# Two-layer attention and FP4 feed-forward on eight cores: idle products dropped, four weight chunks rounded late, slot sums in two banks, first weights copied before the moments

## The chip, the cores and the metric

The kernel runs on the eight cores of one Trainium2 chip, each with its own part of the tokens and no exchange between cores. The metric is device time in microseconds of the slowest core. TensorE has two clock levels, 1.2 and 2.4 GHz; the profile gives the granted clock as a share of the upper one.

## The reference, cut to what matters

Two batches of 2048 tokens with 256 channels pass a global attention layer (16 query heads of 16 channels, 4 key heads, keys and values through a 64-wide latent), a local attention layer with a window of 64, and a feed-forward block whose inputs and weights are rounded block by block to FP4.

```python
x = x + global_latent_attn(rmsnorm(x, norm1_w), g_wq, g_kv_down, g_k_up, g_v_up, g_wo)
x = x + local_gqa_attn(rmsnorm(x, norm2_w), l_wq, l_wk, l_wv, l_wo)
...
gate = fp4_linear(x, w_gate)
y = fp4_linear(x, w_up)
return fp4_linear(silu(gate) * y, w_down)
...
x = x + layernorm(attention(layernorm(x)))
x = x + layernorm(feed_forward(layernorm(x)))
```

`fp4_linear` rounds both operands: blocks of 16 along the last axis, scale = max|x| / 6, values rounded to eight levels. The attention is causal: in chunks of 256 tokens a core owns one early and one late chunk, and needs the keys and values of all tokens before them.

## The kernel before, in words

A core holds five tiles of 128 of its own tokens (two blocks of two tiles, and one tile with the 64 tokens ahead of each block, the halo) and 14 tiles of past tokens: eight fixed ones and three slots of two, which belong to one block or the other by core. The stages: fold the weights, with the layernorm's centring and the latent product folded in; project the own tiles; project the past tiles; 52 bursts of scores, exponentials and sums; the output product, the second layer's projection and its local bursts; then for four tiles the gate and up products, rounding, and the down product.

Every engine runs one list of steps. The table PLAN (line 69) gives each step a due time, written down beforehand by a planner from its own costs; `planned` sorts an engine's steps by it and issues them in that order. At run time nothing but this order and the semaphores counts. So a due time is no measured time, and a step that waits holds up all that stands behind it on its engine.

The steps that matter here:
- `fold` (TensorE): first eight idle products, then the fold and the centring of the first weights (L569, L574, L580). `take_w1` (VectorE, L1109) and `w1_copy` (ScalarE, L928 and L931) bring the results into w1; `qkv(0)` (L590) waits for all three. `moments` (L1118) takes layernorm statistics of token tiles, two at a time.
- `keep_busy` (L559) issues products of a constant tile that nobody reads. The table BUSY puts six groups of them behind 188 us in PLAN, each once a given count of sums has been taken; `qkv(0)`, `scores(0)`, `scores(1)` and `sums(0)` issue some too.
- `sums` (L723) adds the products of exponentials and values into one accumulator, bank 6. A chain is a run of bursts into it; when it ends, `take_own`, `take_past` (L1212) or `take_late` on VectorE moves it to SBUF and counts acc_free, and the next chain waits for that.
- `scores` (L655) go to banks 0 to 5 in pairs; `exps` (L982) on ScalarE reads them, two instructions for a burst.
- The FFN weights come in eight chunks. Each takes six steps of `round_weights` on VectorE (`fp4_step`, L219 to L229), three of `scale_weights` on GpSimd (L237, L238) and one transpose, `turn_weights` (L1289). `centre_down` (L1294, L1296) needs all eight.
- Bank 7 is shared by kv, turn_past, wo, turn_x1, qkv2, turn2, output, turn_z, gate_up, turn_h and down in the order of the list SHARED.

## Time and profile before

| | us |
|---|---|
| median of 3 runs (253.56 to 255.32) | 254.63 |
| the profiled execution | 254.36 |
| its span on core 0, the slowest | 252.8 |
| spans of the eight cores | 249.9 to 252.8 |

| engine, core 0 | busy us | share of the span |
|---|---|---|
| PE (TensorE) | 213.8 | 85% |
| DVE (VectorE) | 176.4 | 70% |
| ACT (ScalarE) | 152.2 | 60% |
| POOL (GpSimd) | 106.4 | 42% |

Spans start at a core's first instruction. A timeline row gives start, duration, engine, line, operation, what is written from what, the shapes and the count of instructions merged; in brackets stand the idle time before it and what ended it. One fp32 product has two records, so x4 on L559 are two idle products. Times of a merged row run from the start of its first to the end of its last instruction.

### The profile page before, as it was taken

The numbers are of one execution on the slowest core, as the hardware profiler recorded it, in microseconds if no ns is written. First come the engines' busy times: TensorE is split into PE (matmuls) and PEld (weight loads), VectorE is DVE, ScalarE is ACT, GpSimd is POOL, SyncE is SP. The second block draws the span as 40 slices with busy tenths as digits, with TensorE's granted clock in tenths as the row PEclk, the third lists the DMA queues.
The fourth block names the chain that finished last, engine by engine and source line by source line (L and its number), as shares of the span: only waits on it lengthen the run. The fifth ranks groups of instructions, "written<-read, shape, count | busy, mean of one in ns | idle before, by whom it ended". The sixth has DMA issues, their size and how long they took to land.

```text
span 252.8 us, 6246 instructions; the slowest of 8 cores (249.9 to 252.8 us)
## 1 busy us (share of the span) xinstructions
PE 213.8 (85%) x2030; PEld 122.0 (48%) x2030; DVE 176.4 (70%) x414; ACT 152.2 (60%) x279; POOL 106.4 (42%) x126
## 2 busy tenths in 40 slices
PE   6698789999876878999999899988997846989773
PEld 5456545646332334665543355443464333667552
DVE  3337888775999877789896854555676777458850
ACT  2118446885666776777898657988656626144331
POOL 3058562573899660355486102111321181423710
PEclk9959999999999999999999999999999999799998
DMA  5999203700000000000000000000000000000001
GB/s 121 269 331 307 80 0 117 241 1 3 0 3 0 3 1 4 0 5 0 3 3 3 0 4 3 0 3 1 3 0 1 3 1 0 0 23 0 1 23 41
DMA packets 4783, 10.10 MB, mean 40 GB/s; under 512 B 464, under 2 KB 2448, under 8 KB 4624
## 3 DMA queue, kind: packets, MB, share of 16 engines
q1 hardware_dynamic: 4336, 9.19, 11.8%
q10 hardware_dynamic: 416, 0.52, 0.9%
q8 instruction: 17, 0.28, 0.4%
q14 instruction: 14, 0.11, 0.1%
HBM read 9.18 MB, written 0.52 MB: 38 GB/s over the span
## 4 chain that ended last, share of the span: by engine, by line
PE 51%; issue 13%; DVE 12%; ACT 12%; POOL 6%; DMA 3%; SPq 1%; ACTq 1%; DVEq 1%; POOLq 0%
PE PS L655 16%; PE PS L723 11%; PE PS L904 5%; PE PS L873 5%; ACT probs L982 5%; PE PS L590 3%; DMA xb<-in_xb 3%; PE PS L820 2%; POOL ARENA L237 2%; PE PS L800 2%; PE PS L611 2%; PE PS L846 2%; POOL x L1486 2%; ACT ARENA L1041 1%; DVE SH L1212 1%
## 5 line engine op out<-in xcount | busy, mean ns | idle before, releaser
L982 ACT ACTIVATE probs<-PS 128x1024 f32<-128x1024 f32 (+1 forms) x104 | 97.3, 987 | 32.9 <-PE PS L655 32.4
L723 PE MATMUL PS<-probs,vals 128*32 128x512 f32 (+3 forms) x496 | 55.1, 532 | 6.1 <-DVE SB L1212 3.7
L237 POOL TENSOR_TENSOR ARENA<-ARENA 128x544 f32<-128x544 f32 (+3 forms) x30 | 38.1, 1269 | 48.3 <-DVE ARENA L229 46.0
L873 PE MATMUL PS<-ffT,ARENA 128*128 128x352 f32 x64 | 21.5, 470 | 3.9 <-DVE ARENA L1397 3.3
L655 PE MATMUL PS<-q,kpast 32*128 32x256 f32 (+1 forms) x384 | 23.0, 360 | 1.6 <-ACT probs L982 1.2
L723 PEld LDWEIGHTS PS<-probs,vals 128*32 128x32 f32 (+1 forms) x496 | 11.2, 107 | 24.4 <-issue 22.6
L655 PEld LDWEIGHTS PS<-q,kpast 32*128 32x128 f32 x384 | 16.0, 184 | 12.1 <-issue 11.9
L655 PE MATMUL PS<-qsel,kpast 32*128 32x256 f32 (+1 forms) x288 | 17.3, 360 | 2.8 <-ACT probs L982 2.7
L655 PEld LDWEIGHTS PS<-qsel,kpast 32*128 32x128 f32 x288 | 12.0, 184 | 14.3 <-issue 14.2
L559 PE MATMUL PS<-averages 128*128 128x128 f32 x114 | 16.5, 298 | 1.4 <-POOL eps L1460 1.4
L238 POOL TENSOR_TENSOR ARENA<-ARENA 128x544 f32<-128x544 f32 (+3 forms) x15 | 16.6, 1108 | 2.1
L873 PEld LDWEIGHTS PS<-ffT,ARENA 128*128 128x128 f32 x64 | 11.3, 189 | 12.0 <-issue 7.3
L559 PEld LDWEIGHTS PS<-averages 128*128 128x128 f32 x114 | 15.4, 211 | 2.8 <-issue 2.2
L904 PE MATMUL PS<-ffT,ARENA 128*128 128x256 f32 (+1 forms) x48 | 13.8, 436 | 2.3 <-ACT ARENA L1080 2.3
L225 DVE SCALAR_TENSOR_TENSOR ARENA<-ARENA 128x544 f32<-128x544 f32 (+3 forms) x17 | 13.6, 799 | 0.9
L219 DVE TENSOR_REDUCE ARENA<-ARENA 128x34 f32<-128x544 f32 (+3 forms) x17 | 11.0, 645 | 3.1 <-PE PS L611 2.3
L904 PEld LDWEIGHTS PS<-ffT,ARENA 128*128 128x128 f32 (+1 forms) x48 | 9.5, 213 | 5.6 <-issue 4.3
L1060 ACT ACTIVATE ARENA<-PS 128x176 f32<-128x176 f32 (+1 forms) x12 | 4.4, 363 | 12.7 <-PE PS L873 12.7
L1541 POOL TENSOR_SCALAR small<-small 128x1 f32<-128x1 f32 x5 | 1.0, 204 | 26.0 <-ACT unit L987 25.9
L590 PE MATMUL PS<-w,ARENA 128*128 128x384 f32 x20 | 9.4, 644 | 2.8 <-DVE w L1109 2.8
L1547 POOL TENSOR_TENSOR rot<-rot,rot_s 128x320 f32<-128x320 f32 x5 | 4.3, 862 | 16.6 <-DVE rot_s L522 16.6
L519 DVE TENSOR_TENSOR rot<-qkv_s,rope 128x320 f32<-128x320 f32 x10 | 4.9, 490 | 7.7 <-ACT qkv_s L935 4.1
(153 smaller groups left out, 378.8 us busy)
## 6 DMA issues: line engine op xcount, KB each, us to landing
ARENA<-in_xkT SPq DMA_DIRECT2D x3, 512.0 KB, 11.3
ARENA<-in_xk SPq DMA_DIRECT2D x3, 512.0 KB, 12.0
ARENA<-in_w_gu SPq DMA_DIRECT2D x1, 1408.0 KB, 8.1
ARENA<-in_w_dn SPq DMA_DIRECT2D x1, 768.0 KB, 9.9
xb<-in_xb SPq DMA_DIRECT2D x1, 640.0 KB, 7.4
out<-xb SPq DMA_DIRECT2D x4, 128.0 KB, 1.7
w<-in_l_wqkv SPq DMA_DIRECT2D x1, 384.0 KB, 12.4
w<-in_g_wq ACTq DMA_DIRECT2D x1, 256.0 KB, 3.9
```

Source lines behind the costliest of these rows:

```text
L219: return v.tensor_reduce(s[:, 0, 0:nb], blocks(src), AXIS_X, ALU.max, apply_absolute_value=True)
L225: return v.scalar_tensor_tensor(out=blocks(x), in0=blocks(src), scalar=PRED, in1=s[:, 2, 0:nb].unsqueeze(2).to_broadcast([P, nb, FB]), op0 ...
L237: return eng.tensor_tensor(x, m, x, ALU.subtract)
L238: return eng.tensor_tensor(blocks(dst), blocks(x), s[:, 1, 0:nb].unsqueeze(2).to_broadcast([P, nb, FB]), ALU.mult)
L559: pe.matmul(PS[:, bank, 0:P], averages[:], averages[:], start=True, stop=True)
L590: last = pe.matmul(PS[:, QKV_BANK[i], 0:QKVC], xbT[:, i, k, :], w1[:, k, :], start=(k == 0), stop=(k == DC - 1))
L611: last = pe.matmul(PS[:, PAST_BANK, P * j:P * j + P], xkT[:, k, P * (lo + j):P * (lo + j + 1)], w1[:, k, D:QKVC], start=(k == 0), stop=(k ...
L655: mm = lambda dst, lhs, rhs, start, stop=True: pe.matmul(dst, lhs, rhs, start=start, stop=stop, skip_group_check=True)
L723: return pe.matmul(dst, lhs, rhs, start=start, stop=stop, skip_group_check=True)
L873: last = pe.matmul(PS[:, bank, 0:2 * QUARTER], zT[i % 2][:, k, :], wgu[:, k, 2 * QUARTER * q:2 * QUARTER * (q + 1)], start=(k == 0), stop= ...
L904: last = pe.matmul(PS[:, DOWN_BANK[i], 0:D], fhT[i % 2][0:fw, k, :], wdn[0:fw, k, :], start=(k == 0), stop=(k == len(FC) - 1))
L982: act.activation(probs[:, n % PBUFS, 2 * side:2 * side + 2, 0:w], PS[:, b:b + 2, 0:w], ACT.Exp, scale=SCALE).then_inc(exp_done, 1)
```

## The change

In words:
- `take_w1` stands ahead of the first moments on VectorE; so does `w1_copy` in the table, where ScalarE's order of these stays. On GpSimd rot(0) goes ahead of the tokens' factor, and three of the values later. On ScalarE root(0) comes after the fourth `qkv_copy`, and exps(0) ahead of root(4) and q_copy(1). On TensorE scores(0) goes ahead of turn(1), with k_copies(0) early on VectorE.
- The six groups of BUSY go, thirty products. In the opening `keep_busy` is cut from 2 to 0 in qkv(0), from 8 to 5 in scores(0), from 4 to 0 in scores(1), and from 5 to 4 in sums(0). The eight in `fold` stay.
- The first two rounding steps come earlier. Steps 24 to 47 of `round_weights`, so chunks 4 to 7, stand behind the first two items of the second layer, which had been mixed with them; scale_weights(4) to (7) and turn_weights(4) to (7) follow, and `centre_down` stands between take_late(1) and take_late(2), no longer ahead of both.
- Six slot chains alternate between banks 6 and 7; a chain waits for the last take of its own bank. A chain in bank 7 first waits for the past keys' last copies, and wo(0) for the last chain there.
- Further neighbours are exchanged in the second layer and the first feed-forward tiles, kv(3), qkv2, turn2, output and turn_z among them, with SHARED to match. From gate_up(3) on, TensorE's order is that of before without the idle products.

The diff, with PLAN cut to the rows that tell of this:

```diff
 PLAN = dict(
-    moments=(9.37, 10.6, 12.19, 26.28, 28.59, 30.17, 31.76, 32.99, 35.19, 37.05),
-    w1_copy=(11.46, 11.92),
-    take_w1=(11.81,),
-    qkv=(11.85, 14.15, 15.46, 16.75, 18.06),
...
+    w1_copy=(8.14, 8.56),
+    take_w1=(8.14,),
+    qkv=(8.62, 10.08, 11.39, 12.68, 13.99),
+    moments=(9.37, 10.6, 12.98, 23.65, 26.61, 28.18, 29.77, 31.0, 33.2, 35.69),
...
-    busy=(189.269, 213.309, 219.919, 221.059, 229.399, 234.389),
...
+SUM_BANK = [7 if c in range(len(OWN_CHAINS) + 1, len(OWN_CHAINS) + 2 * SLOTS, 2) else 6 for c in range(len(CHAINS))]
+
+
+def bank_free(burst):
+
+    c = chain_of(burst)
+    return max([n + 1 for n in range(c) if SUM_BANK[n] == SUM_BANK[c]], default=0)
...
-BUSY = [(8, 19), (3, 20), (6, 20), (2, 20), (7, 20), (4, 20)]
...
-        acc = PS[:, 6, :]
+        def acc_of(burst):
+            return PS[:, SUM_BANK[chain_of(burst)], :]
...
             def qkv(i):
                 if i == 0:
-                    keep_busy(2, 4)
                     pe.wait_ge(w1_done, 3)
...
-                        keep_busy(8, 6)
+                        keep_busy(5, 6)
                         pe.wait_ge(masks_in, 16)
...
                         pe.wait_ge(own1["qkv_out"], 5)
-                        keep_busy(4, 4)
...
                 if m == 0:
-                    keep_busy(5, 6)
+                    keep_busy(4, 6)
...
                 if SUMS[m] in OPENING:
-                    after(pe, acc_free, chain_of(SUMS[m]))
+                    after(pe, acc_free, bank_free(SUMS[m]))
+                    if SUM_BANK[chain_of(SUMS[m])] == PAST_BANK:
+                        pe.wait_ge(past["k_out"], 2 * len(GROUPS))
+                acc = acc_of(SUMS[m])
...
                 if n == 0:
                     pe.wait_ge(late_in, 64)
+                    pe.wait_ge(acc_free, max(c + 1 for c in range(len(CHAINS)) if SUM_BANK[c] == MID_BANK[0]))
...
-            def busy(m):
-                count, taken_ = BUSY[m]
-                pe.wait_ge(acc_free, taken_)
-                keep_busy(count, 6)
-
...
                 count = len(OWN_CHAINS) + n + 1
                 v.wait_ge(pv_mm, summed(PAST_CHAINS[n]))
+
+                v.wait_ge(acc_free, count - 1)
+                acc = acc_of(PAST_CHAINS[n])
```

## Rows read from the trace of the kernel before

**Rows 1.** Spans and granted clock of the cores (the answer by cores)

```profile
core 0: 252.8 us, clock 0.976
```

**Rows 2.** Timeline, TensorE, core 0: the opening

```profile
7.17 1.99 PE L574 MATMUL PS<-w,x1T 128*128 128x256 f32 x8
...
13.21 9.43 PE L590 MATMUL PS<-w,ARENA 128*128 128x384 f32 x20 [2.77 <-DVE w L1109]
...
32.00 1.16 PE L559 MATMUL PS<-averages 128*128 128x128 f32 x8
```

**Rows 3.** Timeline, VectorE, core 0: the opening

```profile
10.65 0.75 DVE L1118 BATCH_NORM_STATS2 stats<-xb 128x6 f32<-128x256 f32 x2 [4.72 <-DMA xb<-in_xb]
...
12.53 0.42 DVE L1109 COPY w<-PS 128x256 f32<-128x256 f32 x1
```

**Rows 4.** Timeline, ScalarE, core 0: last weight copy, first and last exponentials

```profile
9.89 0.37 ACT L928 COPY w<-PS 128x256 f32<-128x256 f32 x1 [0.27 <-PE PS L580]
...
28.61 1.92 ACT L982 ACTIVATE probs<-PS 128x1024 f32<-128x1024 f32 x2
...
199.10 1.07 ACT L982 ACTIVATE probs<-PS 128x512 f32<-128x512 f32 x2
```

**Rows 5.** Stretches, TensorE: start:end length, busy (count), granted clock, DMA share, GB/s

```profile
13.00:18.00 5.00, 4.79 (x8) 0.50 1.02 331
...
213.00:221.00 8.00, 5.58 (x21) 0.79 0.00 0
...
223.00:228.00 5.00, 4.16 (x25) 1.00 0.09 30
...
core 2: us, PE busy (x), PEclk, DMA share, GB/s
...
200.00:210.00 10.00, 8.19 (x20) 0.66 0.00 1
```

**Rows 6.** Timeline, TensorE, core 2: the opening

```profile
8.09 3.18 PE L574 MATMUL PS<-w,x1T 128*128 128x256 f32 x8
...
12.63 6.69 PE L590 MATMUL PS<-w,ARENA 128*128 128x384 f32 x20
```

**Rows 7.** Timeline, ScalarE, core 2: a projection's copy, first and last exponentials

```profile
18.12 0.48 ACT L935 COPY qkv_s<-PS 128x384 f32<-128x384 f32 x1
...
25.81 1.92 ACT L982 ACTIVATE probs<-PS 128x1024 f32<-128x1024 f32 x2
...
196.16 1.06 ACT L982 ACTIVATE probs<-PS 128x512 f32<-128x512 f32 x2
```

**Rows 8.** Stretches, core 0: length, busy PE, PEld, DVE, ACT, POOL, clock, DMA

```profile
118.00:136.00 18.00, 17.43 (x171) 8.40 (x171) 16.30 (x36) 15.37 (x25) 11.35 (x12) 1.00 0.01 3
...
136.00:176.00 40.00, 36.74 (x399) 17.47 (x402) 22.25 (x55) 31.66 (x52) 8.41 (x10) 1.00 0.01 2
```

**Rows 9.** Waits, core 0, 60 to 112 us: us in total, times, longest

```profile
PE PS L723 <- DVE SB L1212: 3.7, 4, 1.1
```

**Rows 10.** Timeline, TensorE, core 0: the feed-forward end

```profile
216.58 4.71 PE L904 MATMUL PS<-ffT,ARENA 128*128 128x256 f32 x12 [0.43 <-ACT ARENA L1080]
...
223.69 1.50 PE L559 MATMUL PS<-averages 128*128 128x128 f32 x12
...
226.89 2.60 PE L873 MATMUL PS<-ffT,ARENA 128*128 128x352 f32 x8 [0.48 <-ACT ARENA L1052]
...
232.35 1.73 PE L559 MATMUL PS<-averages 128*128 128x128 f32 x14
...
234.89 3.02 PE L904 MATMUL PS<-ffT,ARENA 128*128 128x256 f32 x12 [0.81 <-ACT ARENA L1080]
...
238.55 1.06 PE L559 MATMUL PS<-averages 128*128 128x128 f32 x8
...
240.65 3.02 PE L904 MATMUL PS<-ffT,ARENA 128*128 128x256 f32 x12 [1.04 <-ACT ARENA L1080]
```

**Rows 11.** Timeline, VectorE, core 0: centre_down

```profile
141.20 1.75 DVE L1294 TENSOR_REDUCE down_sums<-ffT 128x6 f32<-128x1536 f32 x1
```

More of the change, by code:

```diff
@@ L83 @@
-    values=(15.05, 17.06, 19.06, 20.16, 23.16),
-    lengths=(16.05, 18.17, 18.67, 23.65, 24.16),
-    rot=(16.15, 18.15, 20.71, 22.25, 25.92),
-    root=(16.66, 18.83, 19.37, 24.26, 24.79),
-    unit_k=(17.61, 19.61, 21.7, 24.89, 26.91),
-    unit_q=(17.7, 20.33, 21.94, 25.82, 27.51),
-    turn=(19.35, 20.89, 25.07, 31.78, 35.8),
-    q_copy=(20.43, 21.8, 27.43, 33.99, 36.91),
-    k_copies=(22.4, 23.03, 27.97, 34.56, 38.62),
-    scores=(21.65, 28.67, 33.05, 36.58, 41.73, 45.39, 49.38, 52.6, 55.85, 61.95, 65.19, 68.55, 71.36, 73.78, 76.43, 78.85, 81.5,
-        83.92, 86.58, 89.01, 91.65, 95.29, 98.24, 101.47, 104.26, 107.63, 110.12, 113.54, 116.6, 120.15, 123.29, 126.01, 128.47,
-        131.79, 134.79, 137.31, 139.71, 142.65, 144.81, 147.91, 150.4, 152.84, 155.46, 158.91, 161.91, 165.13, 167.53, 170.15,
-        173.3, 177.28, 191.59, 195.63),
@@ L166 @@
[L166 to L175 removed]
+    centring=(3.11, 4.35),
@@ new lines @@
+    fold=(3.4, 8.04),
+    ones=(5.16, 7.86),
+    fold_copy=(6.13,),
+    w1_copy=(8.14, 8.56),
+    take_w1=(8.14,),
+    qkv=(8.62, 10.08, 11.39, 12.68, 13.99),
+    moments=(9.37, 10.6, 12.98, 23.65, 26.61, 28.18, 29.77, 31.0, 33.2, 35.69),
+    qkv_copy=(10.18, 11.49, 12.78, 14.09, 15.63),
+    square=(10.81, 12.12, 13.41, 15.15, 16.26),
+    rotate=(11.81, 14.52, 16.13, 18.29, 21.53),
+    rot=(13.08, 16.01, 17.46, 20.02, 23.12),
+    token_factor=(13.99, 27.92, 29.77, 32.32, 37.0),
+    lengths=(14.01, 17.27, 17.78, 21.02, 23.14),
@@ new lines @@
+    root=(14.62, 17.88, 18.42, 21.63, 24.27),
+    unit_q=(15.66, 20.1, 20.56, 22.68, 24.9),
+    unit_k=(16.92, 18.92, 19.47, 22.58, 24.9),
+    turn=(17.54, 21.81, 22.57, 29.41, 33.42),
+    values=(18.37, 20.93, 21.48, 22.03, 24.03),
+    q_copy=(18.95, 24.8, 25.22, 31.61, 34.53),
+    k_copies=(19.47, 25.36, 25.98, 32.58, 35.06),
+    scores=(19.04, 27.16, 30.67, 34.2, 38.25, 41.89, 45.88, 50.22, 54.74, 59.61, 62.83, 66.19, 68.61, 71.03, 73.46, 75.88, 78.3,
+        80.72, 83.15, 85.57, 87.99, 90.91, 94.23, 97.44, 100.23, 103.1, 106.76, 110.35, 113.41, 116.45, 118.85, 121.97, 124.69,
+        128.22, 130.63, 133.29, 135.81, 138.75, 140.91, 144.01, 146.01, 148.41, 151.18, 154.53, 157.63, 160.63, 163.73, 166.23,
+        168.86, 173.05, 188.59, 192.63),
@@ new lines @@
+    root2=(110.14, 114.37, 131.57, 157.87, 184.05),
+    unit_k2=(110.78, 115.0, 132.75, 158.5, 184.68),
+    unit_q2=(110.78, 115.11, 132.93, 159.02, 184.77),
+    turn2=(112.63, 115.67, 134.41, 159.85, 185.33),
+    q2_copy=(113.93, 117.03, 160.98, 186.53),
+    k2_copies=(114.47, 119.42, 134.81, 161.5, 187.9),
+    take_late=(138.7, 143.27, 149.41, 171.83, 178.99, 197.12),
+    centre_down=(145.75,),
+    window_quotients=(150.2, 151.72, 179.89, 199.61),
+    output=(156.75, 162.85, 181.45, 201.17),
@@ L176 @@
+    dequantise_h=(199.71, 213.59, 223.19, 228.85),
+    turn_h=(206.57, 208.89, 220.47, 223.83, 228.81, 229.81, 233.8, 235.37),
+    hT_copies=(208.15, 209.48, 222.22, 225.58, 229.89, 230.54, 234.87, 236.46),
+    down=(210.3, 226.39, 231.38, 236.38, 237.27),
+    root2f=(212.82, 228.89, 233.88, 238.9),
+    y=(213.93, 230.15, 234.97, 239.99),
+    dequantise_zv=(215.34,),
+    dequantise_hv=(232.38,),
+    last_chunk=(236.48,),
 )
@@ L1222, in take_late @@
                 v.wait_ge(pv_mm, summed(LATE_CHAINS[n]))
+                acc = acc_of(LATE_CHAINS[n])
                 if kind == "fixed":
```

159 lines of the change are left out of this document (67 added, 92 removed).

## The prediction

> **What bounds the kernel now.** I read the list of cores first: core 0 is the slowest, with a span of 252.8 us [rows 1]. The profiled execution took 254.36 us, so 1.56 lie around the span. The median of the three runs is 254.63, 0.27 above this execution.
>
> Next the timelines of core 0's opening, engine by engine, beside those of core 2. The reader is to see that TensorE waits for the folded weights: its first product of the projection starts at 13.21 behind VectorE's copy of 12.53, and that copy stands in VectorE's queue behind four tiles of moments, which wait for xb to land (10.65) [rows 2, 3]. The other two copies were done at 10.26 (9.89 + 0.37) [rows 4]. After the wait the clock is at the lower level: 0.50 from 13 to 18, that is 1.2 GHz [rows 5]. The five projections take 9.43 us, against 6.69 on core 2, which ran them at the upper level [rows 2, 6]. The first softmax exponentials start at 28.61 on core 0 and at 25.81 on core 2 [rows 4, 7].
>
> Then the far end of the same rows: the last exponentials start at 199.10 and 196.16 [rows 4, 7]. The 2.80 us between the two cores at the start are 2.94 at the end of the attention. So what the opening loses or wins is carried through 170 us of work, hardly changed. The queues are in a fixed order and every step hangs on the one before.
>
> Last the stretches and the waits. From 118 to 176 TensorE is busy 17.43 of 18 and 36.74 of 40 us [rows 8], and in 60 to 112 its sums wait 3.7 us for VectorE to empty the one accumulator [rows 9]. In the feed-forward end TensorE and its neighbours alternate: products, three short ScalarE steps, products. Five of the six late bursts of idle products lie in gaps from 215 on; three of them stand in the rows, at 223.69, 232.35 and 238.55 [rows 10]. They end before the work that follows could start, so they cost nothing themselves. A half clock does cost there: the same twelve products of the down projection take 4.71 at 216.58 and 3.02 at 234.89, a difference of 1.69 us, and granted clock over 213 to 221 was 0.79 [rows 5, 10].
>
> **The change part by part.**
>
> *First weights ahead of the moments.* take_w1 waits for the centring products, which end at 9.16 on core 0 (7.17 + 1.99) [rows 2]. Put first, it is done by about 9.7. The last of the three copies then is ScalarE's, done at 10.26 [rows 4], and the projection can start at about 10.5 (the start lags by 0.26: 12.53 + 0.42 to 13.21). That is 2.7 us earlier, and TensorE no longer idles before it. At the upper level the five take 6.69, not 9.43, another 2.74 us, so they end at 17.2 and not 22.6.
>
> Not all of it arrives. ScalarE's first root now stands behind the fourth projection's copy, VectorE's unit_q[0] waits for that root, and rotate, lengths and the second root queue behind it. For core 0 I count the first exponentials at 23.5, 5.1 us earlier.
>
> But core 0 isn't then the slowest. On core 2 the centring products took 3.18 us and ended at 11.27; behind them come the last fold product and its copy, and the projection started at 12.63 [rows 6]. There the moments held nothing back, and the move gives nothing (cores 4 and 5 repeat this). In core 2's times the new order goes: fourth copy 18.12 to 18.60 [rows 7], root to 19.3, unit_q to 19.7, a rotation and two lengths to 21.4, two roots to 22.3, q_copy and k_copies to 23.3, scores 23.5 to 25.2, exponentials at 25.4, where they stood at 25.81. The steps between are estimates, with the spacing of these engines' instructions on that core. Three of eight cores start so, hence I expect one in any execution, and the slowest core's gain is 28.61 - 25.4 = 3.2 us. The ends: 0.4 (if only core 2's own gain counted) and 5.1 (if no core starts like core 2). I take 3.2.
>
> *Fewer idle products in the opening.* The four products in front of scores(1) start at 32.00 and end at 33.16, so they delay work by about 1.1 us on core 0 [rows 2]. Without them scores(1) waits for the key copies instead: one root and two q_copies are now queued between the two exponentials. I count about the same distance as before, so 0. The bounds are a gain of 1.1, and a loss of 1.7 (the price of a half clock of the down products [rows 10]) if the clock falls for want of them.
>
> *Sums over two banks.* Slot chains alternate between banks 6 and 7, so a chain no longer waits for the take of the chain before. The row to gain from is 3.7 us in four waits [rows 9]. The last of the four isn't won: wo(0) now waits for the slots' last take in bank 7, with scores(22) queued behind it on TensorE. About 3.0 stay as the upper bound. The lower is 0: VectorE, which takes them, works through its queue in a fixed order, and a chain ahead of it only waits later. The new wait for the past keys' copies is for work two bursts old by then, and costs nothing.
>
> *Four weight chunks late.* 24 rounding steps and four transposes leave 92 to 141 us in part for later. No instruction is added or taken away, and no DMA moves except the FFN weights' load, which SP issues after the last statistics, and which comes earlier with the opening. VectorE is busy 16.30 of 18 us in 118 to 136 and 22.25 of 40 in 136 to 176 [rows 8]: the later stretch has room, the earlier little. What becomes late is centre_down. It now stands in front of the third take_late and the first window quotients; its first half took 1.75 us [rows 11] and the second is as wide, so up to 3.5 lost if that queue sets the end there. Banks and chunks together: between 3.0 gained and 3.5 lost. I take 0.5 gained, near the middle, since the two pull against each other on one engine.
>
> *No idle products behind the opening.* The thirty products go; 0 is gained directly. They covered gaps until the next work of 3.20 us (223.69 to 226.89, with one short transpose within), 2.54 (232.35 to 234.89) and 2.10 (238.55 to 240.65) [rows 10]. With the products in, no core's clock fell in any of these (core 0's 1.00 over 223 to 228 stands for them [rows 5]). Where such cover was thin or missing it did: in 213 to 221 on six cores (core 0's 0.79 stands for them) and in 200 to 210 on four (core 2, 0.66) [rows 5]. That is 10 falls in 16 chances, 0.6 for each gap. Three bared gaps make 1.9 falls on a core, and the slowest of eight has at least that: I take two. One costs 1.69 where all its time falls on products, and less where part falls on idle time; I take 1.5. Loss: 3.0 us. The ends: 0, and three at 1.69, or 5.1.
>
> The Trainium skill, "TensorE: Matmul & The Clock Gate", section "Loop structure matters more than you think", says that a long wait between bursts of matmuls sends the array back to its cold clock. By that rule taken strictly each bared gap falls, the tail's loss is the upper end, 5.1, and the time 256.0, inside the forecast's own range below; the trace agrees in part, with 10 of 16.
>
> *Sum.* 254.36 - 3.2 - 0.5 + 3.0 = 253.7; in terms of the median, 0.27 more: **253.9 us**, 0.3% under 254.63. A measurement of this kernel can tell about 1%, so 252.1 to 257.2 counts as no change.
>
> **The rivals.**
>
> *The clock holds.* Two of the three bared gaps are shorter than the opening's 2.77 us [rows 2], and products stand on both sides of each. For it: four of eight cores came through 200 to 210 at full clock. Against it: the six falls beside 215. The time: 254.63 - 3.2 - 0.5 = 250.9, 1.5% faster. With the middle's bound of 3.0 it would be 248.4.
>
> *The clock falls wherever products went.* The place is the three bared gaps and the first scores; the price is 1.69 each in the tail and 1.7 once in the opening: 254.63 - 3.7 + 5.1 + 1.7 = 257.7, 1.2% slower. It decides from the point where the slowest core has four new falls. For it: TensorE waited 2.77 us before 13.21 [rows 2] and ran at 0.50 behind it [rows 5], and a gap of 3.20 is longer. Against it: the gap at 238.55 is the shortest, and in 200 to 210 four of eight cores kept their clock with no idle products there.
>
> *The opening doesn't come earlier on the slowest core.* The projections still run at the lower level on some core, now for another reason, and its exponentials start near 28.5: 254.63 - 0.5 + 3.0 = 257.1, at the upper edge of no change. Against it: between 9.16 and 10.5 TensorE still has the last fold product to do, so its wait is short.
>
> **How the numbers follow.** The forecast 0.46, its own range 252.0 to 256.5; the clock holds 0.28; it falls everywhere 0.16; no gain in the opening 0.10. The range reaches from just under the first rival to the second, 250.6 to 257.6. Faster by over 1%: 0.28, and 0.04 for a forecast with the middle's gain. Slower by over 1%: 0.16, half of the 0.10, and 0.01 for the forecast's edge: 0.22. Within 1%: 0.46.
>
> **What would show it.** In the profile after: take_w1 ahead of the first moments, and the projection at about 10.5 on cores like 0, at 12.6 on cores like 2; first exponentials between 23.5 and 25.5 on all cores; the same lead, give or take 1.5 us, at the last exponentials; the waits of the sums on VectorE mostly gone; and in the last 40 us two or more stretches at 0.50 on the slowest core, with the twelve down products near 4.7 in one of them. I am wrong if the granted clock stays at 1.00 behind 222 us, if first exponentials on some core start after 27, or if the lead of the opening is lost or doubled before the last exponentials.

## The result and the profile after

The change makes the kernel slower: 262.0 us (median of four runs, 261.5 to 263.6) against 254.1 (four runs beside them), a ratio of 1.032 with an interval of 1.029 to 1.036. Forecast were 253.9 us and a range of 250.6 to 257.6. The profiled execution took 263.59 us, the longest of the four; its slowest core spans 261.9. In some executions part of the cores run at a granted clock of about 0.81 for a long stretch, whatever the kernel; ratios (but that of run 14) leave such executions out, and the means of runs 14 and 15 leave out such cores.

The list of cores of the changed kernel, beside [rows 1]. The granted clock is lower on seven of the eight cores than in the kernel before, where it was 0.970 to 0.993.

```profile
core 0: 257.2 us, clock 0.960
core 1: 253.8 us, clock 0.973
core 4: 261.9 us, clock 0.948
core 6: 256.1 us, clock 0.973
```

To see where the time went, I cut each core's span at the starts of six of the 52 exponentials in ScalarE's timeline (numbered from 0). Core 4's exponentials 0, 1, 8, 49, 50 and 51 stand here, to be read with [rows 4, 7].

```profile
26.24 1.92 ACT L987 ACTIVATE probs<-PS 128x1024 f32<-128x1024 f32 x2
...
33.82 1.94 ACT L987 ACTIVATE probs<-PS 128x1024 f32<-128x1024 f32 x2 [4.61 <-PE PS L661]
...
60.33 1.94 ACT L987 ACTIVATE probs<-PS 128x1024 f32<-128x1024 f32 x2 [0.60 <-PE PS L729]
...
179.79 1.08 ACT L987 ACTIVATE probs<-PS 128x512 f32<-128x512 f32 x2 [1.26 <-PE PS L661]
...
197.63 1.94 ACT L987 ACTIVATE probs<-PS 128x1024 f32<-128x1024 f32 x2 [1.53 <-PE PS L661]
...
201.10 1.09 ACT L987 ACTIVATE probs<-PS 128x512 f32<-128x512 f32 x2 [0.44 <-PE PS L661]
```

The means over the eight cores of the profiled executions, in us (start to 0 is from the span's start to exponentials 0, and so on):

| | to 0 | 0 to 1 | 1 to 8 | 8 to 25 | 25 to 49 | 49 to 50 | 50 to end | span |
|---|---|---|---|---|---|---|---|---|
| before | 26.98 | 5.76 | 26.77 | 50.34 | 69.18 | 14.81 | 57.62 | 251.45 |
| after | 25.96 | 7.32 | 26.60 | 48.33 | 71.11 | 16.67 | 62.48 | 258.48 |
| difference | -1.02 | +1.56 | -0.17 | -2.01 | +1.93 | +1.86 | +4.86 | +7.03 |

Three things are to be seen. The opening comes 1 us earlier and gives it back before exponentials 1. The attention gains 2 us where the sums had waited [rows 9], and gives it back behind that. The feed-forward end loses 4.9 us, and up to 7 on core 4 (from 197.63 to 261.95 are 64.32; the slowest core before had 57.32).

The opening on TensorE, core 4, beside [rows 2, 6]: first scores, the four idle products left ahead of the first sums, first sums, second scores.

```profile
23.67 0.61 PE L661 MATMUL PS<-packed 64*128 64x256 bf16 x8 [1.88 <-DVE kown L1150]
...
26.00 1.06 PE L567 MATMUL PS<-averages 128*128 128x128 f32 x8
29.93 1.94 PE L729 MATMUL PS<-probs,vals 128*32 128x512 f32 x8 [2.88 <-DVE kown L1150]
31.80 1.83 PE L661 MATMUL PS<-q,kown 32*64 32x256 f32 x32
```

The first sums wait 2.88 us, and not for the exponentials but for VectorE's key copies. Then they take 1.94 and the scores 1.83 us, where core 2 of the kernel before had 1.07 and 1.12. The same core's VectorE and ScalarE show the chain of that wait:

```profile
28.84 0.42 DVE L533 TENSOR_TENSOR unit<-rot,inv_q 128x256 f32<-128x256 f32 x1 [0.57 <-ACT inv_q L951]
29.19 1.12 DVE L1150 TENSOR_SCALAR kown<-PS,first 128x128 f32<-128x128 f32 x4
```

```profile
28.05 0.31 ACT L949 ACTIVATE inv_q<-ms_q,small 128x20 f32<-128x20 f32 x1
...
28.58 0.63 ACT L955 COPY q<-PS 128x256 f32<-128x256 f32 x2
```

The second and third key copies (L1150) now stand behind the fifth tile's query product (L533); that waits for the fifth root (L949), and the root and the second query copy (L955) stand behind exponentials 0 on ScalarE. Before, the second key copies were done at about 23.8 on core 2 and the first sums waited for the exponentials.

The stretches of core 4 (length, busy time and count of PE, PEld, DVE, ACT, POOL, then clock, DMA share, GB/s), beside [rows 5], and its feed-forward end, beside [rows 10]:

```profile
29.90:33.30 3.40, 3.37 (x40) 1.10 (x40) 3.14 (x14) 0.00 (x0) 1.50 (x4) 0.50 0.00 0
...
193.70:197.20 3.50, 3.50 (x26) 1.66 (x24) 2.12 (x9) 2.00 (x7) 0.00 (x0) 0.51 0.00 0
217.70:227.90 10.20, 9.31 (x18) 5.88 (x19) 4.20 (x12) 1.48 (x6) 4.77 (x3) 0.50 0.04 13
231.30:234.70 3.40, 3.40 (x7) 2.00 (x6) 2.81 (x5) 0.00 (x0) 0.00 (x0) 0.50 0.00 0
241.50:245.00 3.50, 3.50 (x10) 2.34 (x8) 2.04 (x6) 0.00 (x0) 2.11 (x3) 0.51 0.00 0
248.30:251.80 3.50, 3.50 (x9) 2.78 (x9) 1.82 (x4) 0.00 (x0) 0.00 (x0) 0.51 0.10 31
```

```profile
218.59 5.76 PE L914 MATMUL PS<-ffT,ARENA 128*128 128x256 f32 x12 [1.10 <-ACT ARENA L1085]
224.28 4.40 PE L883 MATMUL PS<-ffT,ARENA 128*128 128x352 f32 x8
...
230.98 4.30 PE L883 MATMUL PS<-ffT,ARENA 128*128 128x352 f32 x8 [1.97 <-ACT ARENA L1057]
...
240.70 4.66 PE L914 MATMUL PS<-ffT,ARENA 128*128 128x256 f32 x12 [2.40 <-ACT ARENA L1085]
...
248.11 4.71 PE L914 MATMUL PS<-ffT,ARENA 128*128 128x256 f32 x12 [1.94 <-ACT ARENA L1085]
...
254.99 3.04 PE L914 MATMUL PS<-ffT,ARENA 128*128 128x256 f32 x12
```

Five stretches at the lower level lie behind 185 us on this core, and three of the four down projections run in one. Adding up each core's time at the lower level from 185 us to its last product, the mean is 17.1 us (10.2 to 23.9), against 5.5 before (3.4 to 10.2). Behind 223 us it is 10.0 (3.4 to 15.1), where no core had any before. In the opening every core has a fall that begins at 28.8 to 31.3 us and lasts 3.4 us (6.8 on core 2); before, none had one there.

### The profile page after: what moved, and what is told of

Its sections match the earlier page's. It is cut to its first block, busy times and chain, and to the rows that moved or that the text cites. A ratio compares the mean times of both kernels' runs of the same rounds, so it can differ in the third digit from the quotient of the medians.

```text
span 261.9 us, 6093 instructions; the slowest of 8 cores (253.8 to 261.9 us)
## 1 busy us (share of the span) xinstructions
PE 214.5 (82%) x1950; PEld 116.7 (45%) x1950; DVE 175.9 (67%) x414; ACT 152.6 (58%) x279; POOL 105.6 (40%) x126
## 4 chain that ended last, share of the span: by engine, by line
PE 57%; ACT 19%; issue 11%; DVE 9%; DMA 1%; ACTq 1%; POOL 1%; DVEq 0%; POOLq 0%
PE PS L661 19%; ACT probs L987 11%; PE PS L729 10%; PE PS L883 7%; PE PS L914 7%; PE PS L618 3%; PE PS L830 2%; PE PS L597 2%; PE PS L810 2%; PE PS L856 1%; ACT ARENA L1046 1%; PE PS L582 1%; DMA first<-in_first 1%; DVE SH L1221 1%; DVE rot_s L530 1%
## 5 line engine op out<-in xcount | busy, mean ns | idle before, releaser
L729 PE MATMUL PS<-probs,vals 128*32 128x512 f32 (+3 forms) x496 | 56.5, 540 | 3.9 <-DVE kown L1150 2.9
L883 PE MATMUL PS<-ffT,ARENA 128*128 128x352 f32 x64 | 25.3, 539 | 6.3 <-DVE ARENA L1407 3.7
L914 PE MATMUL PS<-ffT,ARENA 128*128 128x256 f32 (+1 forms) x48 | 18.2, 542 | 5.4 <-ACT ARENA L1085 5.4
L883 PEld LDWEIGHTS PS<-ffT,ARENA 128*128 128x128 f32 x64 | 13.1, 218 | 16.5 <-issue 13.2
L914 PEld LDWEIGHTS PS<-ffT,ARENA 128*128 128x128 f32 (+1 forms) x48 | 12.1, 270 | 10.4 <-issue 8.4
L661 PE MATMUL PS<-packed 64*128 64x256 bf16 (+1 forms) x84 | 7.5, 289 | 6.9 <-ACT probs L987 5.0
L1427 DVE SCALAR_TENSOR_TENSOR xb<-PS,ARENA,xb 128x256 f32<-128x256 f32 x4 | 1.9, 484 | 15.6 <-ACT ARENA L1050 15.6
L1046 ACT ACTIVATE ARENA<-PS 128x256 f32<-128x256 f32 x4 | 1.5, 384 | 18.6 <-PE PS L914 18.6
L661 PE MATMUL PS<-q,kown 32*128 32x256 f32 (+2 forms) x192 | 10.5, 411 | 0.0
L661 PEld LDWEIGHTS PS<-packed 64*128 64x128 bf16 x84 | 3.5, 97 | 14.7 <-issue 14.4
## 6 DMA issues: line engine op xcount, KB each, us to landing
w<-in_g_wq ACTq DMA_DIRECT2D x1, 256.0 KB, 3.8
```

Source lines behind the costliest of these rows:

```text
L661: mm = lambda dst, lhs, rhs, start, stop=True: pe.matmul(dst, lhs, rhs, start=start, stop=stop, skip_group_check=True)
L729: return pe.matmul(dst, lhs, rhs, start=start, stop=stop, skip_group_check=True)
L883: last = pe.matmul(PS[:, bank, 0:2 * QUARTER], zT[i % 2][:, k, :], wgu[:, k, 2 * QUARTER * q:2 * QUARTER * (q + 1)], start=(k == 0), stop= ...
L914: last = pe.matmul(PS[:, DOWN_BANK[i], 0:D], fhT[i % 2][0:fw, k, :], wdn[0:fw, k, :], start=(k == 0), stop=(k == len(FC) - 1))
```

## The experiments

Ratios are to the kernel before, run beside each, with 95% intervals; everything else comes from one profiled execution of each run. A "fall" is a drop to the lower clock level, and a "stand" is a wait of TensorE. "Half clock" is the mean per core of the time at the lower level from 185 us to the last product, and "0 to 1" and the like are means over the cores, as in the table above.

**1. The tail's products back.**

```diff
+    busy=(185.329, 210.299, 216.919, 218.059, 226.389, 231.379),
+BUSY = [(8, 19), (3, 20), (6, 20), (2, 20), (7, 20), (4, 20)]
+    planned(("busy", busy, len(BUSY)), ("fold", fold, 2), ...
```

> The changed kernel with the six groups of idle products of the tail put back (30 products, each group in its old place behind the last scores and the down products), the opening left as changed. Theory A, the bared gaps of the tail make TensorE's clock fall and that is nearly all of the loss: last exponentials to end back from 58 to 61 us on most cores to 53 to 55, total 256 to 258. Rival B, the loss comes from the new order (late rounding, two banks), not from the products: 261 or more, with the products only in the way. Rival C, the falls of the opening carry a good part: 258 to 260.

Measured: 255.8 us, ratio 1.006 (1.004 to 1.009). Half clock 5.1, exponentials 49 to the end 74.2 in place of 79.2. The down projections of its core 0 are at full speed again, with idle products ahead of the second:

```profile
215.84 3.02 PE L918 MATMUL PS<-ffT,ARENA 128*128 128x256 f32 x12 [0.46 <-ACT ARENA L1094]
...
230.79 1.73 PE L571 MATMUL PS<-averages 128*128 128x128 f32 x14
233.33 3.02 PE L918 MATMUL PS<-ffT,ARENA 128*128 128x256 f32 x12 [0.81 <-ACT ARENA L1094]
...
239.09 3.02 PE L918 MATMUL PS<-ffT,ARENA 128*128 128x256 f32 x12 [1.04 <-ACT ARENA L1094]
```

So the tail's products are 6.2 of the 7.9 us by the medians. What the ratio still shows, 0.6%, is not theirs.

**2. The opening's products back, tail bare.**

```diff
+                    keep_busy(2, 4)      # ahead of qkv(0)
-                        keep_busy(5, 6)
+                        keep_busy(8, 6)  # ahead of scores(0)
+                        keep_busy(4, 4)  # ahead of scores(1)
-                    keep_busy(4, 6)
+                    keep_busy(5, 6)      # ahead of sums(0)
```

> The changed kernel with the opening's idle products as before (two before the first qkv, eight and four before the first and second scores, five before the first sums), the tail left bare. Theory A says that the fall at 29 to 32 us goes and exponentials 1 come 1.3 to 1.7 us earlier on every core (32.8 in place of 34.46 on the slowest): 260 to 261. If the fall there stays, because the wait for the first key copies is as long as before and now bare at the same place, 262. If the products themselves push the first scores back, exponentials 0 come later by up to 0.7.

Measured: 264.9 us, 1.042 (1.040 to 1.044). The fall at 30 to 31 us stays on all eight cores, and 0 to 1 grows from 7.32 to 8.64, since the four products ahead of the second scores now run at the lower level. My theory A for the opening is refuted: missing products alone are not the cause. Another 2.6 us go behind exponentials 49, where half clock is 25.6 in place of 17.1 with the same work and no products either: the same bare tail has more falls in one execution than in another.

**3. Both back.** The edits of 1 and 2 together.

> The changed kernel with both the opening's and the tail's idle products back; what is left of the change is the first weights ahead of moments, the late rounding and the two banks. Theory A (clock falls are all of the loss): 253.5 to 256, the two gains of the single runs added. Rival B (the new order costs by itself): 257 or more. If the first weights' gain of 3 us at the opening came through to the end, 251.

Measured: 256.6 us, 1.009 (1.006 to 1.011). The fall at 28 to 31 us is on every core, 0 to 1 is 8.65, half clock 3.4. So what is left of the change (first weights, order, banks) does not gain anything in this order.

**4. The kernel before without the tail's products.**

```diff
-    busy=(189.269, 213.309, 219.919, 221.059, 229.399, 234.389),
-BUSY = [(8, 19), (3, 20), (6, 20), (2, 20), (7, 20), (4, 20)]
```

> The kernel before without the six groups of idle products of the tail, nothing else changed. Theory A: the same loss as in the changed kernel, 4 to 6 us, with two or three more falls of the clock per core behind 185 us: 258 to 260. My forecast's step (two new falls at 1.5 us): 257. Rival B (products of the tail are worth little by themselves, the new order bares the gaps): 254 to 255.5.

Measured: 1.033 (1.030 to 1.036), about 8.4 us. Half clock 21.3 in place of 5.5, exponentials 49 to the end 78.7 in place of 72.4. The loss follows the products, in either order of work. Both pairs give the same price: from exponentials 49 to the end, 6.27 us for 15.8 of half clock here, and 4.94 for 12.0 between the changed kernel and run 1, that is 0.40 and 0.41 us lost for each us at the lower level.

**5. Only the first weights ahead of the moments.**

```diff
-    take_w1=(11.81,),
+    take_w1=(9.36,),
```

> The kernel before with one thing moved: VectorE's copy of its part of the first weights ahead of the first moments, all else (tail products, opening products, one bank, early rounding) as before. My forecast's term for this part: 3.2 us on the slowest core, so 251 to 252, with first qkv at 10.5 to 12.7 on all cores and no qkv at half clock. Rival: the moments, now behind the copy, become the last thing that the first roots wait for (as in the changed kernel, where the first root starts 2 us later than before at the same qkv start on core 2), and the gain is 0 to 1: 253.5 to 255. Rival 2: the chain of the clock moves a half-clock stretch to 29 us, as in the changed kernel, whatever the order of the copies of keys: 254 to 255.5.

Measured: 252.9 us, 0.994 (0.990 to 0.997). The projection starts at 10.3 to 12.7, never at the lower level, exponentials 0 at 24.64 to 26.34, 0 to 1 stays 5.75, and no fall is at 29 us on any core. On the slowest cores the lead of 2.3 us at exponentials 0 is 1.6 at exponentials 51 (199.10 before, 197.54 here): cores 3 and 6 have a fall at 75 us that costs them 1.0 between exponentials 8 and 25, while the other six keep 50.3 there, as before. Both rivals fall: the opening gains, when nothing else in it is moved.

**6. The changed kernel's opening, a first repair.** On top of run 1:

```diff
-    moments=(9.37, 10.6, 12.98, ...   token_factor=(13.99, ...   turn=(17.54, 21.81, ...
+    moments=(9.37, 10.6, 11.75, ...   token_factor=(13.0, ...    turn=(17.54, 18.9, ...
-    q_copy=(18.95, 24.8, ...   k_copies=(19.47, 25.36, ...
+    q_copy=(18.95, 20.6, ...   k_copies=(19.47, 21.2, ...
```

> The changed kernel with the tail's products back (255.8 us so far) and the opening's order mended: the sixth moments and token factor ahead of the first rotation, the second query turn ahead of the first scores on TensorE, the second key copies on VectorE ahead of the roots that wait behind the first exponentials. Theory D, the first sums wait 2.9 us for key copies that stand behind a VectorE product which waits for a ScalarE root behind the first exponentials, and that wait is what makes the clock fall at 29 us: first to second exponentials from 7.2 back to 5.8 us, no fall there, first exponentials 0.5 to 1.5 earlier: 253 to 254.5. Rival: the fall at 29 us comes from the missing idle products or from what lies ahead of it, not from that wait: 255.5 or more.

Measured: 1.010 (1.006 to 1.014). The edit was a poor one: the second turn, put ahead of the first scores, waits for its units, and exponentials 0 go from 25.55 to 28.84. The fall at 29 us is gone and 0 to 1 is 4.99, but a fall now comes at 21 to 25 us, in the new wait (4.06 us on core 0). This run can't tell the wait from the products; it shows that the fall goes where TensorE stands.

**7. The changed kernel with one bank.** On top of run 1:

```diff
-SUM_BANK = [7 if c in range(len(OWN_CHAINS) + 1, len(OWN_CHAINS) + 2 * SLOTS, 2) else 6 for c in range(len(CHAINS))]
+SUM_BANK = [6 for c in range(len(CHAINS))]
```

> The changed kernel with the tail's products back, and all sums in one bank again, in the same order of work. If the second bank was worth nothing (as the equal distance of exponentials 1 to 49 says, 146 us before and after): 255.5 to 256. If it gave what the ten waits for the copies of the sums' bank had cost (3 to 9 us in the stretch 60 to 112): 258 to 260, and the late rounding then gave that much back.

The wait of wo(0) for the chains in bank 7 goes with the edit, as there are none. Measured: 1.018 (1.011 to 1.025), 8 to 25 at 50.0 and 50.1 on the two cores without a fall at 70 us and up to 51.6 on those with one, against 48.34 with two banks. The second bank is worth 1.6 us by itself here, and more where it spares a fall. The first theory (nothing) is refuted.

**8. The kernel before with late rounding.** The last 24 round_weights, four scale_weights, four turn_weights and centre_down at the changed kernel's times plus 3.5 us, all else as before.

> The kernel before with the last four weight chunks rounded, scaled and turned late (behind 118 us by the plan), all else as before. If late rounding moves only work that nothing waits for: 254 to 255.5. If it clears VectorE and GpSimd for the chains in 60 to 112 us: 252 to 253.5. If the turned weights then come too late for the first gate products (178 us) or hold VectorE at 140 to 150 us ahead of the first output: 256 or more.

Measured: 1.014 (1.005 to 1.024). 8 to 25 stays 50.34: late rounding does not clear that stretch. 25 to 49 grows from 69.18 to 72.55, with a fall at 135 to 139 us on five cores; on the three without one it is 71.7 to 72.1.

**9. A narrower repair of the opening.** On top of run 1:

```diff
-    q_copy=(18.95, 24.8, ...   k_copies=(19.47, 25.36, ...
+    q_copy=(18.95, 21.9, ...   k_copies=(19.47, 23.3, ...
```

> The changed kernel with the tail's products back, and two steps of the opening moved: ScalarE's second query copy ahead of the first exponentials in place of behind the fifth root, and VectorE's second key copies ahead of the fifth query products in place of behind them. Theory D (the first sums wait 2.9 us for those key copies, TensorE stands, its clock falls at 29 us, and the second scores and sums run at half speed): first to second exponentials 5.6 to 6.0 us in place of 6.5 to 7.6, no fall at 29 us, first exponentials up to 0.4 later; 1 to 1.5 off 255.8. Rival: the fall at 29 us comes from fewer idle products ahead of it, and stays: 255.5 or more.

Measured: 1.024 (1.015 to 1.032), with single executions between 255.6 and 259.9 us. The wait for the keys is gone: the first sums wait for the exponentials, as before. On cores 0, 2 and 3 no fall comes and 0 to 1 is 4.99. On the other five the clock still falls at 29 to 31 us, 0 to 1 is 5.54 to 5.88, and on core 7 it stays down for 17 us. Core 4, with a fall at 29.0:

```profile
27.84 1.07 PE L733 MATMUL PS<-probs,vals 128*32 128x512 f32 x8 [1.83 <-ACT probs L996]
29.15 2.01 PE L665 MATMUL PS<-q,kown 32*64 32x256 f32 x32 [0.24 <-DVE kown L1159]
```

TensorE waits 1.87 us ahead of the first scores and 1.83 ahead of the first sums there; core 0 has 1.87 and 1.82 and no fall. Theory D alone is not enough either.

**10. First weights, and the sums over two banks, in the order before.** Run 5 with the bank edits of the change and

```diff
-    wo=(93.29, 99.44,
+    wo=(95.9, 99.44,
```

> The kernel before with the first weights ahead of the moments and with the sums over two banks (one output product moved 2.6 us later in the plan, behind the last sums of the second bank); tail and opening products and early rounding as before. The two parts that gave something by themselves (1.6 us, and 2 us between exponentials 8 and 25): 250 to 251.5 if they add. If the second bank only pays in the changed kernel's order, where the sums come sooner: 252.5 to 253.5.

Measured: 0.997 (0.993 to 1.000). 8 to 25 falls to 49.57 from 50.34, so the bank gives 0.8 there; behind it 25 to 49 takes 69.36, and the end 57.95 with half clock 6.4. No gain in the time that this run can tell from run 5. One thing more shows across the runs: with two banks no profiled core falls between 60 and 110 us, and with one bank runs 5, 7, 12, 14 and 16 have a fall at 70 to 75 us on one to six cores, about 1 us each.

**11. The changed kernel with early rounding.** Run 1 with the entries of run 8 at the times before, less 4 us.

> The changed kernel with the tail's products back and the last four weight chunks rounded, scaled and turned early again, as before. If late rounding costs what the stretches say (exponentials 25 to 28: 1.3 us longer than before; 28 to 43: 0.7): 253.5 to 254.5. If it was what cleared the stretch 60 to 112 us: exponentials 8 to 25 get longer by 2 us, from 48.4 to 50.3, and the sum stays at 255.8.

Measured: 1.028 (1.020 to 1.036). 8 to 25 stays 48.29, so the gain there is not the late rounding's. 25 to 49 grows to 74.90 from 71.00, with a fall at 120 to 124 us on all cores. Late rounding in the old order costs 3.4 us, early rounding in the new one 3.9. Each of the two orders is laid out around its own rounding, so the price of late rounding by itself stays open.

**12. First weights, and the opening's products as in the change.** Run 5 with the product lines of run 2 reversed.

> The kernel before with the first weights ahead of the moments and the opening's idle products as in the changed kernel (none ahead of qkv and the second scores, five and four in place of eight and five ahead of the first scores and sums). If those products are what keeps the clock up at 29 us (my forecast's loss bound of 1.7 us): a fall there, 254 to 255. If only the long wait for the key copies makes it fall: no fall, 252 to 253.

Measured: 252.1 us, 0.995 (0.991 to 0.999). No fall at 29 us on any core, and 0 to 1 is 4.67 in place of 5.75. Core 2, where nothing stands between the first sums and the second scores:

```profile
24.78 1.06 PE L559 MATMUL PS<-averages 128*128 128x128 f32 x8
27.50 1.06 PE L721 MATMUL PS<-probs,vals 128*32 128x512 f32 x8 [1.66 <-ACT probs L980]
28.50 1.12 PE L653 MATMUL PS<-q,kown 32*64 32x256 f32 x32
```

In this order, where the first sums do not wait for key copies, the opening's products are not needed, and the four ahead of the second scores cost their own 1.1 us.

**13. The changed kernel with both sets of products and the narrower repair.** The edits of 3 and 9.

> The changed kernel with the tail's and the opening's idle products back, and with the second query copy and key copies ahead as in the run with those two moved. If the fall at 29 us needs both, the stand before the first sums and the missing products (each alone left it on five to eight cores): no fall on any core, first to second exponentials 5.8 on all, last exponentials below 198.5 on the undisturbed cores, 253.5 to 255. If something else of the new order causes it: a fall at 29 us on several cores still.

Measured: 1.007 (1.005 to 1.010). No fall at 29 us on any core, 0 to 1 is 5.77 on all. On core 4:

```profile
27.79 1.06 PE L735 MATMUL PS<-probs,vals 128*32 128x512 f32 x8 [1.62 <-ACT probs L998]
28.79 1.16 PE L571 MATMUL PS<-averages 128*128 128x128 f32 x8
29.88 1.12 PE L667 MATMUL PS<-q,kown 32*64 32x256 f32 x32
```

So in the changed order the fall of the opening had two causes, and either alone could bring it: the stand before the first sums, with the products in (run 3, all eight cores), and the missing products, without that stand (run 9, five of eight). Undoing both removed it. TensorE's waits ahead of the first scores and the first sums, the same on all cores to 0.02 us, are 1.88 and 2.88 us in the changed kernel, 1.20 and 2.64 in run 3, 1.87 and 1.83 in run 9; without a fall they are 1.20 and 1.63 here and 1.04 and 1.67 in run 12, where the products are missing too but the order is that of before. The mean span is 251.24, 0.2 under the kernel before; the slowest core, whose first projection started at 14.22, has 253.9.

**14 and 15. Half of the tail's groups each, in the kernel before.**

```diff
-BUSY = [(8, 19), (3, 20), (6, 20), (2, 20), (7, 20), (4, 20)]
+BUSY = [(8, 19), (3, 20), (6, 20), (2, 20)]   # 14: front; 15: back is [(7, 20), (4, 20)]
```

> The kernel before with the first four groups of the tail's products kept (19, those ahead of the first down products and around the last turns of z) and the last two left out (7 and 4 ahead of the second and third down products). By the half-clock time of the kernel without any (21.3 us a core behind 185 us against 5.5, for 8 us of loss, about 0.5 us for one): if each group guards its own gap, two more falls of 3.4 us, 3 to 3.5 us of loss: 257 to 258.5. If the loss of one place runs into the next, so that the front groups carry most: 255 to 256.

> The kernel before with only the last two groups of the tail's products (7 and 4, ahead of the second and third down products); the first four (19 products) left out. If each group guards its own gap: falls at 189 to 220 us as in the kernel without any (about half of its loss), none more at 237 to 250: 257 to 259, and this loss and that of the run with the front groups kept add up to the loss of the run with none. If the parts overlap: both together more than the whole.

With the front groups: 1.017 (1.000 to 1.034), too wide to use. Read are cores 0 to 3, 6 and 7: half clock 10.2, with falls at 232 to 241 us on five of the six. Of the run with the back groups, which gives no time to compare, cores 2 to 5 are read: falls at 188 to 190 us on each, one near 216 as six cores had before, and none behind 228. From exponentials 49 to the end, the front groups alone take 74.5, the back groups alone 74.3, all of them 72.4 and none 78.7. So each half costs about 2 us when it is missing, and both cost 6.3. Behind 223 us the time at the lower level is 4.0 us a core with the front groups alone, 1.7 with the back groups alone, and 10.9 with none (run 4). Each half guards its own gaps, and together they do more than that. With one profile each, this is indicated and not settled.

**16. More products in the tail.** Run 12 with three more groups, in gaps that still stood bare:

```diff
-    busy=(189.269, 213.309, 219.919, 221.059, 229.399, 234.389),
+    busy=(189.269, 199.5, 203.5, 211.0, 213.309, 219.919, 221.059, 229.399, 234.389),
-BUSY = [(8, 19), (3, 20), (6, 20), (2, 20), (7, 20), (4, 20)]
+BUSY = [(8, 19), (6, 20), (10, 20), (12, 20), (3, 20), (6, 20), (2, 20), (7, 20), (4, 20)]
```

> The kernel before with the first weights ahead, the opening's products as in the changed kernel (252.1 us so far), and three more groups of products in gaps of the tail that are still bare: 6 behind the last sums, 10 ahead of the last output product, 12 between the first two turns of h. If the remaining half-clock stretches (one to three per core behind 185 us, 5.1 us in the mean) go: up to 2.5 us, 249.5 to 251.5. If the products stand in the way of what the engine waits for, or the fall at 213 us stays whatever stands there: 252 to 253.5.

Measured: 252.6 us, 0.995 (0.992 to 0.998), as run 12. No core has any half clock behind 185 us. Yet exponentials 50 to the end take 57.99 on the mean, 57.49 in run 12 with half clock 5.1. The new groups on core 2:

```profile
200.68 1.58 PE L559 MATMUL PS<-averages 128*128 128x128 f32 x12 [1.07 <-DVE wtok L1227]
202.09 1.35 PE L871 MATMUL PS<-ffT,ARENA 128*128 128x352 f32 x4
203.28 0.38 PE L854 MATMUL PS<-first,ARENA 128*128 128x128 f32 x2
203.50 2.40 PE L559 MATMUL PS<-averages 128*128 128x128 f32 x20
205.73 1.03 PE L844 MATMUL PS<-wo,mix 128*128 128x256 f32 x4
...
211.37 2.84 PE L559 MATMUL PS<-averages 128*128 128x128 f32 x24
```

Each group ends where the next product starts. On core 3 of run 12, at full clock and without them, the same three gaps (from the end of the work before to the next product) are 1.75, 1.61 and 1.98 us; here they are 2.48, 2.07 and 2.51. The three gaps are 1.7 us longer with the groups in them, which takes back what the clock gives.

**17. The parts that gave something, together.** The kernel before with the first weights ahead (run 5), the opening's products of the change (run 12) and two banks with wo moved (run 10).

> The kernel before with three parts that each gave something on the means of the eight cores: the first weights ahead of the moments (first exponentials 1.2 us earlier), the opening's products as in the changed kernel (first to second exponentials 4.67 in place of 5.76), and the sums over two banks with the one output product moved (exponentials 8 to 25 in 49.6 in place of 50.3); tail products and early rounding as before. If they add, the mean of the spans is 247.5 to 248.2, and the time 250.5 to 251.8. If the part that the slowest core sees is set by how late its first qkv starts and by the falls of the clock at 200 us, the time stays at 251.8 to 252.8 while the means fall.

Measured: 251.6 us (251.0 to 252.0), 0.988 (0.984 to 0.991). It beats the kernel before by 1.2% and the changed one by over 4%. The mean span is 248.84, so the means do not go below run 12's 248.45; the spans lie close together (247.6 to 250.1).

**18. The last output weights product ahead of the gate product.** On run 13:

```diff
-    wo=(93.31, 95.41, 121.07, 143.12, 176.27),
+    wo=(93.31, 95.41, 121.07, 143.12, 175.0),
```

> The changed kernel with both sets of idle products and the earlier key copies (exponentials 49 to 50: 16.27 on every core, before 14.81), and the last item's output weights product put ahead of the first gate product on TensorE in place of behind it. If that gate product in front is the 1.3 to 1.5 us by which the stretch is longer: 14.8 to 15.1. If what follows is set by VectorE's and ScalarE's work and not by when this product runs: 16.1 to 16.3, no change in time.

Measured: 1.009 (1.006 to 1.011). On core 0 the product starts 1.05 us behind the start of exponentials 49 (2.03 in run 1), but 49 to 50 gets longer, from 16.27 to 17.57, and the mean span from 251.24 to 252.81. That order is not the cause; what costs 1.3 to 1.5 us between exponentials 49 and 50 stays open.

## Why the prediction was wrong

**No idle products behind the opening: the failed step, and the largest.** The step was "Three bared gaps make 1.9 falls on a core, and the slowest of eight has at least that: I take two", at 1.5 us each, 3.0. The price was right: 3.41 us at the lower level (core 4's shortest stretch) by 0.41 are 1.4. The count was not. The half clock grew by 11.5 us in the mean, three to four such stretches, and from 3.4 on the slowest core before (core 0) to 23.9 on core 4, six.

Most of it came where the step had looked. Of the 11.5 us, 10.0 lie behind 223 us, where the three gaps are: about three stretches on the mean core and over four on core 4 (15.1 us), not 1.9. What failed is the chance of 0.6 for each gap. It was taken from the kernel before, where a gap had products in the gaps beside it. With the front groups still in place the two gaps bared in run 14 do fall that often: 4.0 us a core, 0.6 of a stretch for each gap. With everything gone they fall far more often (10.9 us in run 4), more than the two halves one by one give together (5.7). That gaps without products make each other worse is so indicated by runs 4, 14 and 15, with one profile each; why they do stays open.

A smaller part came from two bursts that the step left out, of eight and of three products:

```profile
188.70 1.95 PE L559 MATMUL PS<-averages 128*128 128x128 f32 x16
...
215.32 0.83 PE L559 MATMUL PS<-averages 128*128 128x128 f32 x6
```

Without them a stretch begins at 193 to 194 us on cores 4 and 5 (at 188 to 193 us on seven cores of run 4 and on all four that are read of run 15), and one near 217 on all eight cores, where six had one before.

The tail's loss is 6.2 us by run 1, not 3.0, above even the end of 5.1. By the rule of the Trainium skill ("TensorE: Matmul & The Clock Gate", section "Loop structure matters more than you think"), taken as strictly as in the prediction, the tail's loss was to be 5.1 and the time 256.0; the trace agrees with its direction and goes further.

**First weights ahead of the moments: the start as forecast, the size off, and given back.** As forecast the projection never ran at the lower level and started at 10.7 on cores like 0. But the slowest core's exponentials 0 came at 27.16 (core 6), not 25.4. Of that, 0.46 is its later projection (13.09, not 12.63). For the rest, core 2's count can be laid against its timeline: the fourth copy and the first root came as counted (18.16 and 19.16; 18.12 and 19.3 were forecast), then VectorE's and ScalarE's rows read

```profile
19.33 0.90 DVE L533 TENSOR_TENSOR unit<-rot,inv_q 128x256 f32<-128x256 f32 x1 [1.13 <-ACT inv_q L951]
```

```profile
25.84 0.31 ACT L949 ACTIVATE inv_q<-ms_q,small 128x20 f32<-128x20 f32 x1 [2.56 <-DVE ms_q L1140]
26.59 0.22 ACT L951 ACTIVATE inv_q<-inv_q 128x20 f32<-128x20 f32 x1 [0.44 <-ACT inv_q L949]
26.72 1.92 ACT L987 ACTIVATE probs<-PS 128x1024 f32<-128x1024 f32 x2
```

The query product took 0.90 us, where the same product takes 0.42 at 26.98 on this core, and the lengths ended at 22.10, not 21.4. The scores ended at 25.83, not 25.2, and exponentials 0 did not follow at once: the fourth root, which waits for VectorE's fourth lengths, stands ahead of them on ScalarE, and I had left it out of that queue. Together 1.3 us (26.72 against 25.4). The move itself is worth 1.6 us (run 5), half of my 3.2: there exponentials 0 come at 26.34 at the latest, and 0.7 us go in a fall at 75 us.

**Fewer opening products: 0 was the wrong end in this order.** "I count about the same distance as before" failed: 0 to 1 is 7.32, not 5.76. I had seen that two query copies and a root were queued between the exponentials, and that the second scores wait for the key copies behind them, but not that the first sums, ahead of those scores, wait for them too. Either that stand or the missing products can bring the fall (runs 3 and 9); only with both undone is it gone (run 13). The loss bound of 1.7 is close to the 1.56 measured. Without the stand the gain bound is what comes: 1.1 (run 12).

**Two banks and late chunks: 0.5 gained, in truth about 1 lost.** The bank did what was forecast: the sums' waits of [rows 9] are gone, and 8 to 25 is 2.0 shorter, 1.6 of it by the bank (run 7). Core 0's waits from 60 to 112 us after, where TensorE now waits for the exponentials more than before (3.0 us):

```profile
PE PS L661 <- ACT probs L987: 5.5, 10, 0.6
PE PS L729 <- DVE SH L1221: 0.5, 2, 0.3
```

Behind it the new order loses 1.8 between 25 and 49 and 1.5 between 49 and 50, at full clock (run 1). This lies inside the bounds that I gave (3.0 and 3.5), with the other sign. centre_down is not shown to be the cause.

**The rivals.** "The clock falls wherever products went" is the one that happened; I gave it a chance of 0.16, and 257.7 us. It, too, fell short: it counted four new falls on the slowest core, where core 4 has the time of seven, six in the tail and one in the opening. "The clock holds" is refuted by the 10.0 us behind 223. "The opening doesn't come earlier on the slowest core" did not happen as put: the latest exponentials 0 came at 27.16 and not near 28.5, though that is later than the 27 that I had named as a sign of being wrong. The sum with what was measured, on the slowest cores (0 before, 4 after): exponentials 0 -2.37, 0 to 1 +1.82, 1 to 49 -0.20, 49 to 50 +2.89, to the end +7.00, together +9.14 of span (252.81 to 261.95).

## What to carry to other kernels

Filler products are paid for by everything behind them. Before taking them out, walk through each of their places, early ones too, and count the gaps as they will be without all of them, not one by one: a rate of falls that was read beside other filler was too low here. When a copy is moved to the front, follow each queue to the first instruction that another engine waits for: here a root and the key copies were late next, and the gain was spent there. Filler was worth its gap and no more: the groups of run 16, which made their gaps longer, cost what the clock gave back.

## What the runs showed of the hardware

A us at the lower level cost 0.40 to 0.41 us of the time from exponentials 49 to the end (runs 1 and 4), less than the 0.5 that the down products alone lose (4.71 in place of 3.02 us, with 3.41 us at the lower level). That the rest of it falls on waits is likely and not shown. In the opening the clock fell behind waits of TensorE that are under 3 us: on all eight cores behind 1.20 and 2.64 us (run 3), on five of eight behind 1.87 and 1.83 us (run 9), where the cores without a fall had the same waits, and on none behind 1.20 and 1.63 (run 13). On core 7 of run 9 the clock then stayed at the lower level for 17 us, from 29.0 to 46.1. And a tail with no half clock at all was no faster than one with 5 us of it, as the products that held the clock made their gaps longer (runs 16 and 12).
